# A two-branch transformer block: weight loads in column quarters, one Hadamard stage of the last tile on TensorE, and int8 rounding, copies and factors on other engines

**Profiler page.** One profiled execution on the slowest core, in us unless ns is written; L12 is line 12 of the kernel. 1 busy time (PEld: TensorE's weight loads), 2 busy tenths in 40 slices (PEclk: granted clock), 3 DMA queues, 4 the chain that ended last, 5 costly groups with the idle time before them and its releaser, 6 DMA issues.

```text
span 132.1 us, 3216 instructions; the slowest of 8 cores (126.5 to 132.1 us)
## 1 busy us (share of the span) xinstructions
PE 115.3 (87%) x1337; PEld 91.9 (70%) x1337; DVE 92.9 (70%) x179; ACT 73.9 (56%) x124; POOL 36.2 (27%) x40
## 2 busy tenths in 40 slices
PE   6369999999999999986899979967798889789981
PEld 2066699999899976874688868747777385647450
DVE  2262637730979996541986887979999999976972
ACT  4001737791189849698497876738563743472020
POOL 1360000049074680700955380184000000000000
PEclk9999999999999999999779999999999999999999
DMA  2799999993000003980000000000000020022002
GB/s 34 167 317 292 302 352 282 345 331 123 0 0 15 7 0 63 285 283 6 5 0 0 5 0 5 0 5 0 0 0 5 0 79 2 5 79 79 0 0 79
DMA packets 5453, 11.74 MB, mean 89 GB/s; under 512 B 768, under 2 KB 1152, under 8 KB 5440
## 3 DMA queue, kind: packets, MB, share of 16 engines
q1 hardware_dynamic: 5152, 11.42, 27.9%
q0 software_dynamic: 128, 0.13, 0.5%
q10 hardware_dynamic: 160, 0.00, 0.1%
HBM read 10.50 MB, written 1.05 MB: 87 GB/s over the span
## 4 chain that ended last, share of the span: by engine, by line
PE 57%; DVE 17%; ACT 9%; issue 8%; DMA 3%; POOL 2%; SPq 1%; DVEq 0%; ACTq 0%
PE bank L420 26%; PE bank L576 5%; PE bank L394 4%; PE bank L560 3%; PE bank L413 3%; PE bank L481 3%; DMA u<-w 3%; PE bank L490 2%; PE bank L539 2%; DVE u L1115 2%; ACT late L816 2%; DVE had_signs L972 2%; DVE u_lo L1119 2%; ACT late L820 2%; DVE hid L1128 2%
## 5 line engine op out<-in xcount | busy, mean ns | idle before, releaser
L286 POOL TENSOR_TENSOR gT<-gT 128x256 f32<-128x256 f32 x12 | 9.1, 782 | 9.3 <-ACT gT L802 9.1
L1375 POOL TENSOR_TENSOR s<-s,srow 128x512 f32<-128x512 f32 x8 | 8.4, 1052 | 9.0 <-DVE srow L1056 9.0
L1362 POOL TENSOR_TENSOR wv_lo<-v_kd,wv_hi 128x1024 fp32r<-128x1024 f32 x2 | 4.7, 2386 | 18.9 <-ACT wv_hi L743 18.9
L560 PE MATMUL bank<-q1T,up_w 128*128 128x128 bf16 x128 | 8.2, 219 | 1.6 <-DVE q1T L1105 1.6
L1034 DVE SCALAR_TENSOR_TENSOR s<-bank,cst_sb 128x512 f32<-128x512 f32 x8 | 5.3, 686 | 5.8 <-PE bank L481 5.7
L420 PE MATMUL bank<-h_hi,wq_hi 128*128 128x256 f32 x32 | 9.3, 289 | 0.0
L576 PE MATMUL bank<-had_signs,u_hi 128*128 128x256 f32 x32 | 8.3, 295 | 0.9 <-DVE u_lo L1119 0.8
L752 ACT ACTIVATE h_hi<-bank 128x512 fp32r<-128x512 f32 x4 | 2.4, 599 | 11.9 <-PE bank L394 11.9
L420 PE MATMUL bank<-h_lo,wq_hi 128*128 128x256 f32 x32 | 9.0, 281 | 0.0
L420 PE MATMUL bank<-h_hi,wq_lo 128*128 128x256 f32 x32 | 9.0, 281 | 0.0
L560 PEld LDWEIGHTS bank<-q1T,up_w 128*128 128x128 bf16 x128 | 7.2, 98 | 2.4 <-DVE q1T L1105 2.1
(11 more groups left out here) (139 smaller groups left out, 346.1 us busy)
## 6 DMA issues: line engine op xcount, KB each, us to landing
x_in<-x SPq DMA_DIRECT2D x4, 256.0 KB, 8.0
k_bd<-wkT SPq DMA_DIRECT2D x2, 512.0 KB, 6.9
s<-wqT SPq DMA_DIRECT2D x2, 512.0 KB, 10.1
v_kd<-wvT SPq DMA_DIRECT2D x1, 1024.0 KB, 13.2
late<-upT SPq DMA_DIRECT2D x1, 1024.0 KB, 18.5
hid<-upT SPq DMA_DIRECT2D x1, 1024.0 KB, 19.7
late<-downT SPq DMA_DIRECT2D x1, 1024.0 KB, 6.2
hid<-downT SPq DMA_DIRECT2D x1, 1024.0 KB, 7.2
```

The source lines that it names most:

```text
L286: eng.tensor_tensor(dv[:, :, n], sv[:, :, 0], sv[:, :, 1], op).then_inc(done, 1)
L560: mm = pe.matmul(ps45[:, m * P:(m + 1) * P], up_w[:, k, m * P:(m + 1) * P], q1T[:, k, :], start=(k == 0), stop=(k == KC - 1))
L1362: pool.tensor_tensor(part(w_lo["wv"], *k), staged("wv", *k), part(w_hi["wv"], *k).bitcast(F32), ALU.subtract).then_inc(p_wvlo, 1)
L1375: pool.tensor_tensor(s[:, c % 2, heads(r), :], s[:, c % 2, heads(r), :], srow[:, 2, heads(r)].unsqueeze(2).broadcast_to([P, 8, T]), ALU.mu ...
```

**Timings so far.**

| what | value |
| --- | --- |
| time, median of 3 (lowest to highest) | 135.26 us (133.7 to 136.22) |
| the profiled execution: its time, its span | 133.88 us, 132.1 us |
| span of the 8 cores | 126.5 to 132.1 us |
| busy: TensorE, VectorE, ScalarE, GpSimd | 115.3, 92.9, 73.9, 36.2 us |
| mean granted TensorE clock, by core | 0.960 to 1.000 |

**Computes.**

```python
# cond: one 64x64 matrix (and bias) out of 8, chosen per sequence; cond2: one of 200
h = einsum('bct,bcd->bdt', x, w1[i1]) + bias[i1][:, :, None]
q, k, v = (split_heads(h @ W.T) for W in (Wq, Wk, Wv))
x = x + (softmax(q @ k.T / sqrt(32) + alibi) @ v).merge_heads() @ Wo.T
g = einsum('bct,bcd->bdt', x, w2[i2])
def hbitlinear(x, w):        # fwht: Hadamard transform over the features
    y = fwht(x); scale = 127 / clip(max(abs(y)), EPS)      # per token
    y = clip(round(y * scale), -127, 127) / scale
    w = clip(round(w / mean(abs(w))), -1, 1) * mean(abs(w))
    return y @ w.T
out = x + hbitlinear(square(relu(hbitlinear(g, up))), down)  # 512 -> 1024 -> 512
```

**Modification.**

- The K and Q weights arrive in eight loads of 128 columns rather than four of 256; ScalarE makes the high part and VectorE the low part a quarter at a time.
- The bias rows and the head mask come with the index table, in place of two small loads of their own. The bias is split ahead of the choice of the condition matrix, and its products contract over 128 rows instead of 8.
- ScalarE writes the scaled activations as int8 (`y1`, `y2`), and VectorE clips both sides in one pass; the copies of the turned activations (`copy_q1t`, `copy_q2t`) move from VectorE to ScalarE.
- The factors that scale the products back (`back1`, `back2`) move from VectorE to GpSimd, and `scale1` has one operation fewer.
- For the last tile alone (`WIDE = 3`) the distance-2 stage goes into TensorE's products, which become 512 columns wide; ScalarE's copy and VectorE's two sums go away, the maximum is taken in two halves, and VectorE does the second half of relu and square.
- Calls are reordered on all engines; three of the four gathers of `w2` on GpSimd stand later in its list; the last run of extra products is 13 long instead of 21.

```diff
-            load_half(sp, "wk", 0)
-            load_half(sp, "wk", 1)
-            load_half(sp, "wq", 0)
-            load_half(sp, "wq", 1)
+            for name in ("wk", "wq"):
+                for m in range(KC):
+                    load_columns(sp, name, m)
...
+            block_signs = (had_signs[:, 0].unsqueeze(1).broadcast_to([P, 4, P]), had_signs[:, 0:2].unsqueeze(1).broadcast_to([P, 2, 2, P]),
+                           had_signs[:, 0:2].unsqueeze(2).broadcast_to([P, 2, 2, P]), had_signs[:, :])
...
+                dst = transformed(f)[:, half * 4 * P:(half + 1) * 4 * P]
+                for m in range(4):
+                    for piece in (u_hi, u_lo):
+                        mm = pe.matmul(dst, piece[:, 4 * half + m, :], block_signs[m],
+                                       start=(m == 0 and piece is u_hi), stop=(m == 3 and piece is u_lo))
...
-            keep_clock(7, kept, bank[0])
+            keep_clock(5, kept, bank[0])
             add_bias(0)
             add_bias(1)
             add_bias(2)
+            keep_clock(3, kept, bank[2])
             cond1(0)
...
-            keep_clock(21, up_w[:, 0, :], bank[6])
+            keep_clock(13, up_w[:, 0, :], bank[6])
...
-                act.activation(y1[:, :], bank[3], ACT.Copy, bias=MAGIC, scale=sc1[:, f % 2, 3:4]).then_inc(a_y1, 1)
+                act.activation(y1[:, :], bank[3], ACT.Copy, scale=sc1[:, f % 2, 2:3]).then_inc(a_y1, 1)
+
+            def copy_q1t(f):
+                act.wait_ge(s_q1t, f + 1)
...
+                act.activation(q1T[:].rearrange("p a b -> p (a b)"), bank[4].bitcast(BF16)[:, 0:D], ACT.Copy).then_inc(a_q1t, 1)
...
+            def last_square():
+
+                dve.wait_ge(s_up, 2 * NPAIR)
+                dve.wait_ge(d_u, 2 * LAST)
+                dve.tensor_scalar(half_blocks(sq, 1), bank[5], 0.0, None, ALU.max).then_inc(d_sq, 1)
+                dve.wait_ge(d_sq, 1)
+                dve.tensor_tensor(half_blocks(sq, 1), half_blocks(sq, 1), half_blocks(sq, 1), ALU.mult).then_inc(d_sq, 1)
...
+            def last_max2(half):
+                dve.wait_ge(s_f2, 2 * LAST + half + 1)
+                dve.tensor_reduce(last_max[:, half:half + 1], bank[4 + half], AX.X, ALU.max, apply_absolute_value=True).then_inc(d_lastmax, 1)
...
             own_rows()
...
+            split_bias()
             pick_w1(0)
-            split_bias()
             pick_w1(1)
...
             less_max(2, 1)
+            gather_w2(2)
             normalize(2, 0)
...
+            back2(0)
+            back1(2)
+            gather_w2(3)
+            back2(1)
+            back2(2)
+            back1(3)
+            back2(3)
```

More of the change, by code:

```diff
@@ L33 @@
 LAST = NPAIR - 1
+WIDE = 3
 H, DH = 16, 32
@@ L81, in adaln_attn_ffn @@
         w2_in = sb("w2_in", [P, NPAIR, T])
[L82 to L85, removed]
+        bias_hi = sb("bias_hi", [P, T], F32R)
+        bias_lo = sb("bias_lo", [P, T], F32R)
+        own_row = sb("own_row", [P, B], F32R)
         first_act = sb("first_act", [P, 1])
@@ L103, in adaln_attn_ffn @@
         gT2 = sb("gT2", [P, KC, P])
-        y1 = sb("y1", [P, D])
+        kept = sb("kept", [P, 4 * P], BF16)
+        y1 = sb("y1", [P, D], I8)
+        y2 = sb("y2", [P, FF], I8)
         q1 = sb("q1", [P, D], BF16)
@@ L142, in adaln_attn_ffn @@
         s_w2 = [sem(f"s_w2_{i}") for i in range(NPAIR)]
-        s_bias = sem("s_bias")
-        s_wk = [sem(f"s_wk_raw{i}") for i in range(2)]
-        s_wq = [sem(f"s_wq_raw{i}") for i in range(2)]
+        s_wk = [sem(f"s_wk_raw{i}") for i in range(KC)]
+        s_wq = [sem(f"s_wq_raw{i}") for i in range(KC)]
         s_wraw = {n: sem(f"s_{n}_raw") for n in names[2:]}
@@ L184, in adaln_attn_ffn @@
         a_upper = sem("a_upper")
+        a_q1t = sem("a_q1t")
+        a_q2t = sem("a_q2t")
         a_y2 = sem("a_y2")
@@ L222, in adaln_attn_ffn @@
         d_hid = sem("d_hid")
+        d_sq = sem("d_sq")
+        d_lastmax = sem("d_lastmax")
         d_max2 = sem("d_max2")
@@ L243, in adaln_attn_ffn @@
         p_g = sem("p_g")
+        p_back1 = sem("p_back1")
+        p_fold1 = sem("p_fold1")
+        p_back2 = sem("p_back2")
         def cond_out(ps):
@@ L269, in by_batch, with transformed @@
             return t.rearrange("p m (e t) -> p e m t", e=2)
+        def transformed(f):
+            return ps45 if f == LAST else ps01
         def ffn_stage(half):
@@ L314, in load_w, with qk_staged, qk_columns, load_columns @@
                 eng.dma_start(flat(t)[:, 0:(k1 - k0) * D].rearrange("p (k n) -> p k n", k=k1 - k0), rows[:, k0:k1, :]).then_inc(s_wraw[name], 16)
-        QK_PIECES = {"wk": [(0, P), (P, 2 * P), (2 * P, D)], "wq": [(0, 2 * P), (2 * P, D)]}
-        def qk_staged(name, c0, c1):
-            half, n = c0 // (D // 2), D // 2
+        def qk_staged(name, m):
             t = {"wk": flat(k_bd)[:, KC * D:], "wq": flat(s)}[name]
[L321 to L327, removed]
+            return t[:, m * D:(m + 1) * D]
+        def qk_columns(w, m):
+            return w[:, :, m * P:(m + 1) * P]
+        def load_columns(eng, name, m):
+            eng.dma_start(qk_staged(name, m), {"wk": wkT, "wq": wqT}[name][m]).then_inc({"wk": s_wk, "wq": s_wq}[name][m], 16)
         def load_ffn_weight(eng, n, half):
@@ L547, in turn_q1 @@
                 else:
-                    pe.wait_ge(d_hid, 2 * f)
+                    pe.wait_ge(a_relu, 2 * f)
+                    pe.wait_ge(d_hid, 2 * min(f, WIDE))
                 for m in range(KC):
@@ L570, in hadamard2 @@
                     pe.wait_ge(d_had, 2)
+                elif f == WIDE and f < LAST:
+                    pe.wait_ge(a_pt, 2 * NPAIR)
+                elif f > WIDE and f < LAST:
+                    pe.wait_ge(a_y2, f)
                 pe.wait_ge(d_ulo, 2 * f + half + 1)
[L572 to L577, removed]
+                if f < WIDE:
+                    for apart in range(2):
+                        dst = bank[4 + apart][:, half * 2 * P:(half + 1) * 2 * P]
+                        for odd in range(2):
+                            for piece in (u_hi, u_lo):
+                                mm = pe.matmul(dst, piece[:, 4 * half + 2 * apart + odd, :], neighbour_signs[odd],
+                                               start=(odd == 0 and piece is u_hi), stop=(odd == 1 and piece is u_lo))
+                    mm.then_inc(s_f2, 1)
+                    return
+                dst = transformed(f)[:, half * 4 * P:(half + 1) * 4 * P]
+                for m in range(4):
+                    for piece in (u_hi, u_lo):
+                        mm = pe.matmul(dst, piece[:, 4 * half + m, :], block_signs[m],
+                                       start=(m == 0 and piece is u_hi), stop=(m == 3 and piece is u_lo))
                 mm.then_inc(s_f2, 1)
@@ L607, in last_turn_q2 @@
                 if half == 1:
-                    pe.wait_ge(d_q2t, LAST)
+                    pe.wait_ge(a_q2t, LAST)
+                else:
+                    pe.wait_ge(a_y2, LAST)
                 for m in range(FC // 2):
@@ L658, in _ @@
             qk(9)
+            qk(10)
             v_product(0)
-            qk(10)
+            qk(11)
             turn_p(0, 0)
-            qk(11)
+            qk(12)
             turn_p(0, 1)
-            qk(12)
+            qk(13)
+            w_total(0)
+            qk(14)
             scores(1)
             pv(0)
-            w_total(0)
-            qk(13)
-            qk(14)
             v_product(1)
+            qk(15)
             o_product(0)
-            qk(15)
             turn_p(1, 0)
@@ L835, in scale_y2, with copy_q2t @@
                 act.wait_ge(d_scale2, f + 1)
+                if f >= 1:
+                    act.wait_ge(d_q2, f)
                 cols = slice(0, FF // 2 if f == LAST else FF)
-                act.activation(hid[:, f % 2, cols], hid[:, f % 2, cols], ACT.Copy, bias=MAGIC, scale=sc2[:, f % 2, 4:5]).then_inc(a_y2, 1)
+                src = hid[:, f % 2, :] if f < WIDE else transformed(f)
+                act.activation(y2[:, cols], src[:, cols], ACT.Copy, scale=sc2[:, f % 2, 4:5]).then_inc(a_y2, 1)
+            def copy_q2t(f):
+                act.wait_ge(s_q2t, f + 1)
+                if f == 0:
+                    act.wait_ge(d_fready, 4)
+                else:
+                    act.wait_ge(s_down, f)
+                act.activation(q2T.rearrange("p a b -> p (a b)"), q2t_out, ACT.Copy).then_inc(a_q2t, 1)
             def w_abs_sum(n, half):
@@ L849, in _ @@
             act.wait_ge(d_zero, 1)
-            act.activation(first_act[:, :], y1[:, 0:1], ACT.Copy)
-            act.dma_start(bias_rows[:, :], bias_table).then_inc(s_bias, 16)
-            act.dma_start(head_mask, cst[:, H * T + 2 * P:]).then_inc(s_mask, 16)
+            act.activation(first_act[:, :], kept[:, 0:1], ACT.Copy)
             copy_hi(0)
             copy_hi(1)
-            split_qk_weight("wk", 0)
-            split_qk_weight("wk", 1)
-            split_qk_weight("wk", 2)
+            split_columns("wk", 0)
```

(150 more changed lines are left out.)

189 lines of the change are left out of this document (70 added, 119 removed).

**Outcome.** The edit saved 3.3% of the run time.

The changed kernel takes 129.84 us (median of 4, 129.48 to 130.27), against 134.63 us for the kernel before in the same comparison (median of 4): a ratio of 0.967, 95% interval 0.958 to 0.975, or 4.8 us less. The profiled execution took 130.27 us; its slowest core is core 1.

A forecast was written before the change was run, and what follows sets the result against it. Bounds: TensorE's late start at the front, TensorE fully busy to 45 us, VectorE in the second half. The forecast summed 3 + 2 + 1.3 = 6.3 us off 135.26, giving 129.0 us, range 126.4 to 132.4.

The forecast's parts named there:

- The front: Start of the kernel: with the bias split first, bias products fall into the wait for the condition matrix; about 3 us saved.
- the sign matrices: Operations of 2.71 us at 45 us in the kernel before: they leave a critical place, saving another 0.5 us.
- Smaller weight pieces: After the front, TensorE busy to 45 us: the lead carries on unless these arrive late, which was doubted; no size given.
- VectorE's relief: Second half, VectorE the limit: copies move to ScalarE, back factors and one first-scale operation go too; 1.5 us saved.
- The last tile: Last tile: parallel relu and square, copy, sums and half the maximum leave the chain, wider products grow; net 1.3 us saved.
- The way to the other side: Last three tiles: GpSimd's late gathers and factors and ScalarE's copies add some 1.5 us wait each; not faster, 134 us.

**Why the time was foretold and most of its parts were not.**

**The main cause.** About 4 of the 4.8 us are TensorE's clock at the front. In the kernel before TensorE stood still for 2.7 to 3.4 us ahead of the bias products, and its products then ran at the lower level, 1.2 GHz by their pitch of 0.21 us for 256 columns, until 14 to 20 us. With the bias split first, the bias products fill that wait, and the pitch is 0.12 us from 4.5 to 8 us on, by core. The front alone, put into the kernel before, took 129.19 us against 133.17. Eleven more extra products in the old wait, and nothing else, took 129.26. All the rest of the change, with the old order of the front, took 133.54 us against 134.82, a ratio of 0.996 (0.991 to 1.002); in that run GpSimd also held up VectorE on all eight cores (see the sign matrices below), which costs about 3 us.

The Trainium skill, page "TensorE: Matmul & The Clock Gate", section "What's actually happening", says that an idle TensorE is clocked at 1.2 GHz and a busy one at 2.4. The pitches of 0.21 and 0.12 us agree in kind.

**The front, counted at 3 us: the right place, the wrong size.** The prediction saw that the bias products would move into the wait and that the first condition products would start near 7.3 us; they start at 6.7 to 7.8. It took the measured durations for fixed and so counted only the 2.90 us of the bias products that left the path. But 12 products of 256 columns in 2.90 us, 0.24 each, already were products at the lower level, and so was everything up to 14 to 20 us. By the scores of tile 0 the lead was 4.9 us. What moving the bias products is worth without the clock wasn't tried.

**Smaller weight pieces, doubted to arrive late: late on one core of eight.** On the slowest profiled core of the changed kernel the chain of waits ran over a K weight load that landed at 15.36 us, and TensorE then stood for 2.2 us. On the other seven cores, and on all eight in the changed kernel taken again, TensorE's timeline shows no wait from 11 to 24 us. With only the front changed and the weights still in four loads, it waited 0.5 to 2.1 us there on every core, and the scores of tile 0 began at 26.1 us; in the changed kernel with GpSimd's hold removed they began at 24.9. So the rest of the change did carry the lead on, though the smaller loads weren't tried alone.

**VectorE's relief, counted at 1.5 us: nothing.** Its busy time fell from 14.28 and 13.67 to 12.65 and 11.45 us in two stretches of 15. Yet from the scores of tile 3 to the last down product the median core took 52.1 us before and 52.3 after, although the last tile within it became 0.4 us shorter, and 51.8 to 52.3 in every variant. The copies became longer on ScalarE, 0.60 us for 0.42 and 1.02 for 0.68, and the shorter one stayed a link of the chain of waits, 0.61 us where VectorE's had been 0.44. Taking a near-full engine's busy time for the limit was the step that failed: the chain of waits runs in turn through TensorE, ScalarE and VectorE here. How much the copies and the factors each did wasn't tried.

**The sign matrices, counted at 0.5 us: the row was misread.** The two operations took 2.71 us in the kernel before and 0.49 after, with twice the columns. They had not been slow work but work held by GpSimd's subtractions of the output weight, which ran from 44.0 to 48.9 us; with the eleven more extra products, where they stand in the same place, the first of the two ended at 41.18 us and GpSimd's first subtraction at 41.10. The change moved them away, and the next VectorE operation to meet the same subtractions was an addition of one element: 4.92 us on two of eight cores in one profile of the changed kernel, on all eight in another. On the slowest core TensorE, which needed its result, stood still for 3.96 us, and its next twelve products ran at the pitch of the lower level, 0.21 us. With GpSimd made to wait for that addition the changed kernel took 127.36 us against 133.17. On the same chip the changed kernel with the last tile's distance-2 stage back on VectorE, held on all eight cores, took 129.66. So about 2.3 us of the gain went there: held cores take about 3 us longer from the scores of tile 0 to those of tile 3.

The Trainium skill, page "SBUF — State Buffer", section "Who interferes with whom", says that a VectorE instruction with two SBUF inputs contends with a GpSimd instruction that reads SBUF. The addition agrees, 0.16 us alone and 4.92 beside GpSimd.

**The last tile, counted at 1.3 us (its terms add up to 1.4): about 0.4.** The products grew by 1.84 us, as counted (1.8). The copy and the two sums left, as counted, but the joined maximum added 0.17 and the scaling from PSUM took 0.76 instead of 0.50; from the start of these products to the last down product 7.99 us remained of 8.17. From the end of the up products to the first sum of the second transform it took 1.54 us instead of 1.78, so relu and square in parallel gave 0.24 us and not 0.7: the two VectorE passes (1.40 us) start only when the up products end, and before, ScalarE's passes over the first half already ran beside the up products. Putting the distance-2 stage back on VectorE changed 7.99 to 8.10.

**The way to the other side.** The prediction feared waits of 1.5 us in each of the last three tiles from ScalarE's copies in a fixed order and from GpSimd's late gathers (all four stand later in its list, not three) and factors. GpSimd did take gain back, but once, in the first half, and by holding VectorE rather than by being late. So the total, 6.3 us foretold and 4.8 measured, came near by luck: the front brought more than its 3 us, VectorE's relief and the last tile brought 0.4 us of their 2.8, and the hold, which the prediction didn't have, took back about 2.3.

**What to carry to other kernels.**

Before costing a stage, compare the pitch of equal products along the timeline: if it halves later, the stage runs at TensorE's lower level, and filling the wait ahead of it may be worth more than any reordering; here one number (eleven more extra products) brought 3.9 us where the whole change brought 4.8. Compare it on every core: the granted clock showed the low level on four cores of the kernel before and not on the slowest. An operation that takes many times what its size explains is being held: look for what GpSimd does in the same microseconds before moving it, since the hold passes to its successor. And an engine that is 95% busy isn't yet the limit; move work off it only where the chain of waits loses a link, and count the copy's duration on the new engine.

**What the runs showed of the hardware that was not expected.**

- The addition of one element waited through three GpSimd instructions in a row (38.13 to 43.05 us), although its recorded start lies 0.09 us ahead of the first of them. Where the addition ended in time (37.42 to 37.58, GpSimd from 37.91) it took 0.16 us. Two cores of eight were held in one profile of this kernel, and eight in another.
- During GpSimd's subtractions, a VectorE operation of the same size that reads PSUM took 0.16 us (39.26 on core 3, GpSimd busy from 37.91 to 42.8).
- With eleven more extra products, a still TensorE of 1.03 us on one core was followed by the fall to the lower level, and that core's products stayed there for 10 us although TensorE was nearly always busy.
- The granted clock of the kernel before reads 1.00 up to 7 us on every core, though the first seven 512-column products take 3.17 us, 0.45 each, where 21 such products take 4.71 us, 0.22 each, at 121 us. It fell to 0.50 only on four cores, three of which had shown the pitch of 0.12 us for 0.4 us or more at 7.4 to 8.2 us; on the others it went on reading 1.00 at a pitch of 0.21 us.
